# TensorE adds every own term of layer 0, and two groups of layer 1's node loads move ahead of the last chunk's stores, in a two-layer graph kernel

## The chip, the core and the metric

The kernel runs on one core of one Trainium2 chip. The metric is the device time of one execution in microseconds; the kernel before takes 4531.06 us, the median of three executions (4528.36, 4531.06, 4538.78).

## What is computed

12500 nodes with 256 features, 200000 edges sorted by target. Layer 0 is an attention layer with four heads of 16, followed by one gradient step; layer 1 averages over the neighbours. Each is followed by a residual and a layer norm.

```python
ZU = einsum('nd,kdr->knr', Z, U)
logits = (ZU[:, src] * ZU[:, dst]).sum(-1) / sqrt(R)
alpha = segment_softmax(logits, dst)
agg = segment_sum(alpha[..., None] * ZU[:, src], dst)
Z_half = 0.5 * Z + 0.5 * einsum('k,knr,kdr->nd', softmax(head_w), agg, U)
residual = Z_half - (Z_half @ Dmat.T) @ Dmat
x1 = layernorm(x + relu(Z_half + 0.5 * residual @ Dmat - 0.05))

agg1 = segment_mean(x1[src], dst)
out = layernorm(x1 + relu(agg1 @ W_l.T + b_l + x1 @ W_r.T) + x1)
```

Everything that is linear in a node's own features is one matrix product of that node; the kernel calls it the node's own term. The rest of layer 0's node step is the aggregate times a small matrix `G` (64 x 256).

## The kernel before

The nodes are 98 blocks of 128, in 14 groups of `GB` = 7 blocks. The edges are laid out as 128 partitions of 1564 columns, in 46 chunks of `C` = 34 columns.

Layer 0 walks the chunks: GpSimd (POOL) gathers one column of rows by one indirect DMA (L559), VectorE (DVE) forms the running sums, and ScalarE (ACT) and the SyncE queue (SP) move results to memory. In the background TensorE (PE) computes all own terms and stores them to `own[0]`. When the last chunk is done, a short mend joins runs of equal targets that cross partitions: POOL gathers into `got` (L559), DVE and ACT work on small tiles, POOL scatters `got` back (L599, in layer 1 L639).

Then come the node groups of layer 0, between the two layers. TensorE first runs 18 warm-up products (`warm_up`, L811). For a group g, POOL gathers its 7 blocks of sums (`node_gathers`), DVE scales them (`scale`, L1299 to L1315), and TensorE (`dense`) turns the 7 blocks (L788), ACT copies them (L970), and TensorE makes the outputs of the four pairs of blocks, q = 0 to 3 (the last "pair" is one block): an identity product that puts the own term `yg` into the accumulator (L798) and the product with `G` (L800). In the pair q = `BY_DVE` = 1 the own term is not put in by TensorE: DVE adds it in place in the accumulator (L1339) and waits for that through `own_added`. DVE then takes each pair with a maximum (L1342), which adds the residual and the relu together, and goes on with the statistics (L1360, L1367); ACT normalizes one group later (L940, L947) and stores `x1` (L956, L957). SP loads own terms (L461) and `x` (L364, L365) four groups ahead. POOL starts the gathers of layer 1 when all of `x1` is stored.

Layer 1 sums the gathered rows of each chunk in running sums: POOL gathers 34 columns (33 in every third chunk), DVE starts a chunk when its first `CA` = 24 columns have landed (L1407), ACT copies the sums back to the gather's buffer, slot c mod 3 (L998), and SP stores the chunk in two parts (L493 after 24 columns, L496 at the end). SP's queue is in program order: what waits at its head holds everything behind it. After the last chunk comes layer 1's mend (gather L559, DVE L1435, scatter L639), and then the 14 node groups of layer 1 as in layer 0, with the loads of the first four groups (`node_in`, u = 0 to 3) into the buffers of slots 1 and 2 once those chunks are stored. In the code, the order of these at the end of layer 1 on SP is:

```python
for k in range(S1 * NG, NCH - 2):
    store_rows1(k // S1, k % S1)
...
for u in range(2):
    node_in(1, 0, u)
for k in range(NCH - 2, NCH):
    store_rows1(k // S1, k % S1)
...
for u in range(2, NX):
    node_in(1, 0, u)
```

The change touches `dense` and `combine` (the own term of q = 1), the semaphore `own_added`, and this piece of SP's program.

Of the kernel before, what the change touches and what calls it, by code (L numbers as in the profile page):

```python
# [48 lines left out]
def gnn_kernel(nc, x, src, dst, U, Dmat, head_w, W_l, b_l, W_r, out):  # L49
# [8 lines left out]
    GN = GB * P  # L58
    NQ = -(-GB // 2)
    PAIRS = [range(2 * q, min(2 * q + 2, GB)) for q in range(NQ)]  # L60
    BY_DVE = 1
    NP = NB * P
    TAIL = N - (NB - 1) * P
    C = 34
    NCH = 46
# [31 lines left out]
    with ExitStack() as ctx:  # L97
# [6 lines left out]
        def sem(name):  # L104
            return ctx.enter_context(nc.semaphore(name))

        def sems(name, n):
            return [sem(f"{name}{i}") for i in range(n)]
# [179 lines left out]

        n_gathered = slot_sems("n_gathered"); n_loaded = [sems(f"n_loaded{layer}_", NX) for layer in range(2)]; n_stored = slot_sems("n_stored")

        agg_step = sem("agg_step"); own_added = sem("own_added"); n_idx = sems("n_idx", 2); n_scaled = sem("n_scaled"); n_turned = sems("n_turned", 2)
        n_copied = sems("n_copied", 2); n_made = sems("n_made", 2); n_taken = sems("n_taken", 2)
        n_summed = sems("n_summed", 2); n_stats = sems("n_stats", 2); n_mv = sems("n_mv", 2)
        n_std = sems("n_std", 2); n_inv = sems("n_inv", 2); n_rstd = sems("n_rstd", 2); n_normed = sems("n_normed", 2)
# [39 lines left out]
        def _(sp):  # L334
# [176 lines left out]
            with sp.Fori(0, NG - 1) as i:  # L511
                rows1_round(i)
            rows1_round(NG - 1, last_background=True)
            for k in range(S1 * NG, NCH - 2):
                store_rows1(k // S1, k % S1)
            sp.wait_ge(bg_stored[1], 16 * NG)
            sp.wait_ge(r_stored[1], 32 * (NCH // S1))
            for u in range(2):
                node_in(1, 0, u)
            for k in range(NCH - 2, NCH):  # L520
                store_rows1(k // S1, k % S1)
            sp.wait_ge(r_stored[2], 32 * (NCH // S1))
            for u in range(2, NX):
                node_in(1, 0, u)
            more_nodes(1)
            for s in range(2):
                sp.wait_ge(n_stored[1][s], 32 * (NG // 2))
# [119 lines left out]
        def _(pe):  # L647
# [125 lines left out]
            def dense(layer):  # L773
                parts = 1 if layer == 0 else KD
                width = F if layer == 0 else P

                def body(t, u):
                    g, s = NX * t + u, u % 2
                    pe.wait_ge(n_scaled if layer == 0 else n_gathered[1][s],
                               g + 1 if layer == 0 else 16 * GB * (2 * t + u // 2 + 1))  # L780

                    for q in range(NQ):
                        wait(pe, n_copied[layer], NQ * (g - 1) + q + 1)
                        pe.sem_inc(gate, 1)
                        of = aggn[s] if layer == 0 else ng1[s]
                        for j, b in enumerate(PAIRS[q]):
                            for k in range(parts):
                                mm = pe.transpose(T_of[q][0:width, j, k * P:(k + 1) * P],  # L788
                                                  of[:, b, k * width:(k + 1) * width], ident[:, :])
                        mm.then_inc(n_turned[layer], 1)  # L790
                    for q in range(NQ):
                        wait(pe, n_taken[layer], NQ * (g - 1) + q + 1)
                        if layer == 0 and q == 0:
                            pe.wait_ge(n_loaded[layer][u], 48 * (t + 1))
                        pe.wait_ge(n_copied[layer], NQ * g + q + 1)
                        for j, b in enumerate(PAIRS[q]):
                            if layer == 0 and q != BY_DVE:
                                pe.matmul(O_of[q][:, j, :], ident[:, :], yg[u][:, b, :], start=True, stop=False)  # L798
                            for k in range(parts):
                                mm = pe.matmul(O_of[q][:, j, :], turned[q][0:width, j, k * P:(k + 1) * P],  # L800
                                               G[:, :] if layer == 0 else WT[:, 0, k, :],
                                               start=((layer == 1 or q == BY_DVE) and k == 0), stop=(k == parts - 1))
                        mm.then_inc(n_made[layer], 1)

                node_groups_of(pe, body)
# [205 lines left out]
        def _(dve):  # L1011
# [316 lines left out]
            def combine(layer, t, u):  # L1328
                g, s = NX * t + u, u % 2
                there = not (isinstance(t, int) and g == 0)  # L1330
                dve.wait_ge(n_loaded[layer][u], 48 * (t + 1))
                wait(dve, n_normed[layer], g - 1)
                for q in range(NQ + 1):
                    if q < NQ:
                        dve.wait_ge(n_made[layer], NQ * g + q + 1)
                        pair = slice(2 * q, 2 * q + len(PAIRS[q]))
                        if layer == 0 and q == BY_DVE:
                            o = O_of[q][:, 0:len(PAIRS[q]), :]
                            dve.tensor_tensor(o, o, yg[u][:, pair, :], ALU.add).then_inc(own_added, 1)  # L1339
                            dve.wait_ge(own_added, g + 1)  # L1340
                        if layer == 0:
                            dve.tensor_tensor(hg[s][:, pair, :], O_of[q][:, 0:len(PAIRS[q]), :],  # L1342
                                              xn[u][:, pair, :], ALU.max).then_inc(n_taken[0], 1)
                        else:

                            for j, b in enumerate(PAIRS[q]):
                                ins = dve.scalar_tensor_tensor(out=yg[u][:, b, :], in0=O_of[q][:, j, :],  # L1347
                                                               scalar=inv[:, bass.ds(g * GB + b, 1)],
                                                               in1=yg[u][:, b, :], op0=ALU.mult, op1=ALU.add)
                            ins.then_inc(n_taken[1], 1)  # L1350
                            dve.wait_ge(n_taken[1], NQ * g + q + 1)
                            dve.scalar_tensor_tensor(out=hg[s][:, pair, :], in0=xn[u][:, pair, :], scalar=2.0,  # L1352
                                                     in1=yg[u][:, pair, :], op0=ALU.mult, op1=ALU.max
                                                     ).then_inc(n_summed[1], 1)
                    if q == 1 and there:
                        finish_stats(layer, g - 1, 1 - s)
                    if q > 0:
                        dve.wait_ge(n_taken[0] if layer == 0 else n_summed[1], NQ * g + q)
                        for b in PAIRS[q - 1]:
                            dve.bn_stats(stats[s][:, b, :], hg[s][:, b, :]).then_inc(n_stats[layer], 1)  # L1360
                dve.wait_ge(n_stats[layer], GB * (g + 1))
                if layer == 0:
                    dve.sem_inc(n_summed[0], NQ)
                else:
                    dve.sem_inc(gate, 1)
                for b in range(GB):
                    dve.bn_aggr(mv[s][:, b, :], stats[s][:, b, :]).then_inc(n_mv[layer], 1)  # L1367
# [106 lines left out]
```

## Time and profile before

| | |
|---|---|
| median of three executions | 4531.06 us |
| the profiled execution, its own time | 4548.04 us |
| its span in the trace | 4545.9 us |
| mean granted TensorE clock | 0.549 of full speed |
| node groups of layer 0 | about 2254 to 2410 us of the span |
| chunks of layer 1 | about 2422 to 4368 us |
| node groups of layer 1 | about 4388 us to the end |

Times in rows are microseconds from the start of the span unless marked ns. A row of the timeline has the start, the duration, the engine, the line of the code, the operation with what it writes and reads, how many instructions the row merges, and in brackets how long the engine stood idle before it and what ended that; "issue" means that nothing in the profile held it. PEld is TensorE's weight load. A 32-bit product appears as two instructions. The granted clock is a share of 2.4 GHz: 1.00 is 2.4 GHz, 0.50 is 1.2 GHz. The profiled execution is 2.1 us longer than its span, and 17.0 us longer than the median.

### The profile page before, as it was taken

To read this page: it belongs to the slowest core of one execution; us is meant where nothing else is said; L and a number is where in the kernel's file an instruction comes from. 1 tells how busy PE (TensorE), PEld (TensorE's weight loads), DVE (VectorE), ACT (ScalarE), POOL (GpSimd) and SP (SyncE) were. 2 spreads that over 40 slices of the span, in tenths; PEclk is the share of its full clock that TensorE was granted. 3 is DMA by queue.
4 is the path that set the end of the run, shared out by engine and by line. 5 is a ranking of instruction groups with operands and counts; after the bars stand their busy time and mean duration, and the time that the engine had idled before them with its cause. 6 is when DMAs were issued, how large, how long until landed. Compare 5 with 4: busy or idle time off the path is not lost. (4 is left out here: it accounts for less than half of the span.)

```text
span 4545.9 us, 42018 instructions
## 1 busy us (share of the span) xinstructions
PE 929.0 (20%) x3091; PEld 612.3 (13%) x3091; DVE 2283.0 (50%) x9500; ACT 783.3 (17%) x1430; POOL 3311.1 (73%) x3504
## 2 busy tenths in 40 slices
PE   7301112111112000000194211122222221112027
PEld 6301101001001000000052100111111110011026
DVE  2107656666565665566573443344343344334348
ACT  2001101001001000000042222222222222222125
POOL 6677777777777777777565777777777777777755
PEclk6555555556556555555576555555555555555569
DMA  9803243333333322223284666666666666666768
GB/s 345 318 27 122 86 132 96 97 121 97 108 110 96 108 80 89 80 80 119 87 262 142 221 207 232 240 240 240 240 220 221 220 212 205 228 240 232 255 221 319
DMA packets 343366, 795.21 MB, mean 175 GB/s; under 512 B 90534, under 2 KB 231051, under 8 KB 313604
## 3 DMA queue, kind: packets, MB, share of 16 engines
q1 hardware_dynamic: 164706, 380.87, 23.5%
q0 software_dynamic: 138064, 277.00, 20.1%
q10 hardware_dynamic: 40274, 134.62, 7.6%
q14 instruction: 312, 2.56, 0.2%
q8 instruction: 10, 0.16, 0.0%
HBM read 420.40 MB, written 371.83 MB: 174 GB/s over the span
## 5 line engine op out<-in xcount | busy, mean ns | idle before, releaser
L559 POOL DMA_INDIRECT sb_big<-x,sb_idx x1549 | 1464.6, 945 | 512.2 <-issue 471.8
L559 POOL DMA_INDIRECT sb_big<-zu_rows,sb_idx x1542 | 1455.9, 944 | 482.6 <-issue 469.6
L1407 DVE SCALAR_TENSOR_TENSOR ps_V<-ps_V,sb_keepc,sb_big 128x256 f32<-128x256 f32 x1518 | 747.7, 493 | 132.5 <-ACT sb_big L998 79.1
L998 ACT COPY sb_big<-ps_V 128x1024 f32<-128x1024 f32 (+1 forms) x414 | 399.5, 966 | 1289.0 <-DVE ps_V L1407 1286.3
L741 PE MATMUL ps_T<-sb_ident,sb_xg 128*128 128x128 f32 x392 | 114.4, 390 | 2409.4 <-ACT sb_tileT L877 1248.4
L1407 DVE SCALAR_TENSOR_TENSOR ps_V<-ps_E,sb_keepc,sb_big 128x256 f32<-128x256 f32 x46 | 22.7, 492 | 1020.5 <-DMA sb_big<-x,sb_idx 980.8
L741 PEld LDWEIGHTS ps_T<-sb_ident,sb_xg 128*128 128x128 f32 x392 | 71.9, 200 | 2467.4 <-ACT sb_tileT L877 1259.6
L1162 DVE TENSOR_TENSOR_SCAN ps_V<-ps_V,sb_big 128x34 f32<-128x34 f32 x2944 | 355.4, 206 | 10.0 <-issue 10.0
L1213 DVE TENSOR_TENSOR_SCAN sb_big<-ps_E,sb_big 128x34 f32<-128x34 f32 x2944 | 355.3, 202 | 1.6
L1170 DVE TENSOR_TENSOR sb_big<-ps_V,sb_big 128x2176 f32<-128x2176 f32 x46 | 111.5, 2423 | 390.6 <-DMA sb_big<-zu_rows,sb_idx 390.6
L559 POOL DMA_INDIRECT sb_hn<-rows,sb_nidx x196 | 189.5, 967 | 69.2 <-issue 52.7
L898 ACT ACTIVATE sb_ex_sb<-ps_E 128x136 f32<-128x136 f32 x46 | 13.0, 283 | 1138.7 <-DVE ps_E L1191 1138.7
L752 PE MATMUL ps_O<-sb_WT,sb_tileT 128*128 128x256 f32 x392 | 203.3, 674 | 0.0
L764 PE MATMUL ps_T<-sb_ident,sb_scratch 128*64 128x128 f32 x4 | 1.1, 422 | 780.8 <-DVE sb_scratch L1244 780.8
L752 PE MATMUL ps_O<-sb_M,sb_tileT 128*128 128x256 f32 x392 | 132.6, 469 | 29.2 <-ACT sb_hn L883 26.5
L1154 DVE COPY ps_V<-sb_keep 128x34 f32 (+1 forms) x46 | 9.2, 199 | 254.8 <-DMA sb_big<-z_at_start 223.7
L559 POOL DMA_INDIRECT sb_hn<-in_dst_dram,sb_frow_i x98 | 95.9, 979 | 50.0 <-issue 29.6
L1196 DVE TENSOR_TENSOR sb_big<-sb_big,ps_E 128x2176 f32<-128x2176 f32 x46 | 111.4, 2422 | 35.1 <-ACT ps_E L901 35.1
L752 PEld LDWEIGHTS ps_O<-sb_WT,sb_tileT 128*128 128x128 f32 x392 | 115.0, 324 | 81.0 <-ACT sb_tileT L877 45.2
L749 PE MATMUL ps_O<-sb_bias,sb_ones_row 1*128 1x256 f32 x196 | 119.0, 707 | 8.9 <-ACT sb_hn L883 6.5
L584 POOL DMA_INDIRECT z_at_start<-sb_big,sb_scat_i x98 | 95.0, 969 | 31.9 <-issue 31.9
L1172 DVE TENSOR_REDUCE sb_logit<-sb_big 128x136 f32<-128x2176 f32 x46 | 111.4, 2421 | 1.6
(237 smaller groups left out, 1838.0 us busy)
## 6 DMA issues: line engine op xcount, KB each, us to landing
rows<-sb_big SPq DMA_DIRECT2D x46, 3072.0 KB, 10.6
rows<-sb_big SPq DMA_DIRECT2D x46, 1280.0 KB, 13.6
rows<-sb_big ACTq DMA_DIRECT2D x46, 1224.0 KB, 5.4
z_at_start<-sb_big ACTq DMA_DIRECT2D x46, 1088.0 KB, 9.6
sb_big<-z_at_start SPq DMA_DIRECT2D x46, 1088.0 KB, 6.4
sb_zx<-zu_rows SPq DMA_DIRECT2D x2816, 0.2 KB
sb_big<-x SPq DMA_DIRECT2D x1920, 1.0 KB
sb_xg<-in_x_dram SPq DMA_DIRECT2D x36, 768.0 KB, 6.4
```

The costliest lines, as they stand in the source:

```text
L559: pool.indirect_dma_start(to, None, table, bass.IndirectOffsetOnAxis(ap=index.bitcast(U32), axis=0), **more).then_inc(done, 16)
L584: pool.indirect_dma_start(z_at_start, bass.IndirectOffsetOnAxis(ap=scat_i[:, b:b + 1].bitcast(U32), axis=0), zu[:, b, :], None).then_inc(z ...
L741: mm = pe.transpose(T[0][:, k * P:(k + 1) * P], xg[0][:, b, k * P:(k + 1) * P], ident[:, :])
L749: pe.matmul(o, ones_row[:, :], bias[:, :], start=True, stop=False)
L752: mm = pe.matmul(o, tileT[m % 2][:, k * P:(k + 1) * P], right_of[:, k, :], start=(layer == 0 and k == 0), stop=(k == KD - 1))
L998: act.copy(slot1[s][:, cols, :], V0[:, first_word:first_word + width].rearrange("p (c f) -> p c f", f=D)).then_inc(col_copied, 1)
L1162: ins = dve.tensor_tensor_scan(zd_full[:, :, f], kp_ps, zd[s][:, :, f], 0.0, ALU.mult, ALU.add)
L1170: dve.tensor_tensor(zd[s], zd_full, zs[s], ALU.mult).then_inc(product_done, 1)
L1172: dve.tensor_reduce(logit[:, :, :].rearrange("p h c -> p c h"), zd[s].rearrange("p c (h r) -> p c h r", r=R), AX_X, ALU.add).then_inc(zd_u ...
L1196: dve.tensor_tensor(zs4, zs4, wide, ALU.mult).then_inc(weighted, 1)
L1213: ins = dve.tensor_tensor_scan(row0[s][:, :, f], ex[:, 0, f // R, :], zs[s][:, :, f], 0.0, ALU.mult, ALU.add)
L1407: dve.scalar_tensor_tensor(out=sums_at(j), in0=before, scalar=keepc[:, j:j + 1], in1=slot1[s][:, j, :], op0=ALU.mult, op1=ALU.add).then_in ...
```

## The change

TensorE puts in the own term of every pair, q = 1 included; DVE's addition, its semaphore and its wait go. On SP, the loads of the node groups u = 2 and 3 of layer 1 stand between the stores of chunk 44 and the stores of chunk 45, behind a wait for chunk 44's stores; before they stood behind the stores of chunk 45.

```diff
-    BY_DVE = 1
...
             for k in range(S1 * NG, NCH):
                 store_rows1(k // S1, k % S1)
+                if k == NCH - 3:
+                    sp.wait_ge(bg_stored[1], 16 * NG)
+                    sp.wait_ge(r_stored[1], 32 * (NCH // S1))
+                    for u in range(2):
+                        node_in(1, 0, u)
+                elif k == NCH - 2:
+                    sp.wait_ge(r_stored[2], 32 * (NCH // S1))
+                    for u in range(2, NX):
+                        node_in(1, 0, u)
...
-                            if layer == 0 and q != BY_DVE:
+                            if layer == 0:
                                 pe.matmul(O_of[q][:, j, :], ident[:, :], yg[u][:, b, :], start=True, stop=False)
...
-                                               start=((layer == 1 or q == BY_DVE) and k == 0), stop=(k == parts - 1))
+                                               start=(layer == 1 and k == 0), stop=(k == parts - 1))
...
-                        if layer == 0 and q == BY_DVE:
-                            o = O_of[q][:, 0:len(PAIRS[q]), :]
-                            dve.tensor_tensor(o, o, yg[u][:, pair, :], ALU.add).then_inc(own_added, 1)
-                            dve.wait_ge(own_added, g + 1)
```

TensorE, one node group of layer 0, from its seven turns (into `T0`, `E0` and `V0`) to the last output; `ps_O` holds pair 0, `ps_V` the others. Before:

```order
L788 MATMUL ps_V<-sb_ident,sb_big 64x128 x3
L798 MATMUL ps_O<-sb_big,sb_ident 128x256
L800 MATMUL ps_O<-sb_G,sb_big 128x256
L798 MATMUL ps_O<-sb_big,sb_ident 128x256
L800 MATMUL ps_O<-sb_G,sb_big 128x256
L800 MATMUL ps_V<-sb_G,sb_big 128x256 x2
L798 MATMUL ps_V<-sb_big,sb_ident 128x256
L800 MATMUL ps_V<-sb_G,sb_big 128x256
```

Now (all lines of the code below the removed constant have moved up by one):

```order
L787 MATMUL ps_V<-sb_ident,sb_big 64x128 x3
L797 MATMUL ps_O<-sb_big,sb_ident 128x256
L799 MATMUL ps_O<-sb_G,sb_big 128x256
L797 MATMUL ps_O<-sb_big,sb_ident 128x256
L799 MATMUL ps_O<-sb_G,sb_big 128x256
L797 MATMUL ps_V<-sb_big,sb_ident 128x256
L799 MATMUL ps_V<-sb_G,sb_big 128x256
L797 MATMUL ps_V<-sb_big,sb_ident 128x256
L799 MATMUL ps_V<-sb_G,sb_big 128x256
```

The two products with `G` of pair 1, which stood next to each other, each have an identity product ahead of them now.

SP, the stores of chunks 44 and 45 (L493 and L496, two parts each) and behind them the loads of group 2 (L461 own term, L364 and L365 `x1`; the same three for group 3 follow). Before:

```order
L493 DMA rows<-sb_big 128x6144 [waits col_copied]
L496 DMA rows<-sb_big 128x2560 [waits col_copied]
L493 DMA rows<-sb_big 128x6144 [waits col_copied]
L496 DMA rows<-sb_big 128x2560 [waits col_copied]
L461 DMA sb_big<-own 128x7x256 [waits r_stored2]
L364 DMA sb_big<-x 128x6x256
L365 DMA sb_big<-x 128x256
```

Now, with the loads of both groups:

```order
L492 DMA rows<-sb_big 128x6144 [waits col_copied]
L495 DMA rows<-sb_big 128x2560 [waits col_copied]
L460 DMA sb_big<-own 128x7x256 [waits r_stored2]
L363 DMA sb_big<-x 128x6x256
L364 DMA sb_big<-x 128x256
L460 DMA sb_big<-own 128x7x256
L363 DMA sb_big<-x 128x6x256
L364 DMA sb_big<-x 128x256
L492 DMA rows<-sb_big 128x6144 [waits col_copied]
L495 DMA rows<-sb_big 128x2560 [waits col_copied]
```

The six loads of the groups 2 and 3 with their wait for chunk 44's stores now precede the two stores of chunk 45.

## Rows read from the trace of the kernel before

**Rows 1.** One stretch: length; busy PE, PEld, DVE, ACT, POOL; granted clock, DMA share, GB/s.
```profile
2254.00:2410.00 156.00, 151.27 (x470) 78.91 (x470) 101.67 (x350) 70.28 (x162) 92.65 (x98) 0.84 0.66 212
```

**Rows 2.** Timeline of PE, group 0 of layer 0, at full clock.
```profile
2271.20 0.38 PE L788 MATMUL ps_T<-sb_ident,sb_big 128*64 128x128 f32 x2
...
2272.12 0.67 PE L798 MATMUL ps_O<-sb_big,sb_ident 128*128 128x256 f32 x2
...
2273.98 0.70 PE L800 MATMUL ps_O<-sb_G,sb_big 64*128 64x256 f32 x2
...
2275.47 0.70 PE L798 MATMUL ps_V<-sb_big,sb_ident 128*128 128x256 f32 x2
...
2279.24 0.41 PE L788 MATMUL ps_T<-sb_ident,sb_big 128*64 128x128 f32 x2
```

**Rows 3.** Timeline of POOL: first gather of the stage, then the last of group 4.
```profile
2254.95 0.97 POOL L559 DMA_INDIRECT sb_hn<-rows,sb_nidx  x1 [2.09 <-DMA rows<-sb_scratch,sb_end_i]
...
2297.49 0.94 POOL L559 DMA_INDIRECT sb_hn<-rows,sb_nidx  x1 [0.30 <-issue]
```

**Rows 4.** Timeline of PE: first turns of groups 4, 8, 10, 11 and 13.
```profile
2304.95 0.61 PE L788 MATMUL ps_T<-sb_ident,sb_big 128*64 128x128 f32 x2 [1.35 <-DVE sb_big L1315]
...
2340.93 0.38 PE L788 MATMUL ps_T<-sb_ident,sb_big 128*64 128x128 f32 x2 [1.65 <-DVE sb_big L1315]
...
2369.30 0.63 PE L788 MATMUL ps_T<-sb_ident,sb_big 128*64 128x128 f32 x2
...
2383.84 0.63 PE L788 MATMUL ps_T<-sb_ident,sb_big 128*64 128x128 f32 x2
...
2401.22 0.41 PE L788 MATMUL ps_T<-sb_ident,sb_big 128*64 128x128 f32 x2
```

**Rows 5.** Two stretches of the same stage, columns as in rows 1.
```profile
2305.00:2310.00 5.00, 5.00 (x17) 3.12 (x18) 4.93 (x14) 3.69 (x10) 3.78 (x5) 0.67 1.08 382
...
2345.00:2385.00 40.00, 40.00 (x87) 20.66 (x87) 23.69 (x82) 13.84 (x33) 24.54 (x26) 0.50 0.77 244
```

**Rows 6.** Timeline of DVE at the end of the stage.
```profile
2406.88 0.69 DVE L1339 TENSOR_TENSOR ps_V<-ps_V,sb_big 128x512 f32<-128x512 f32 x1
...
2411.96 0.58 DVE L1367 BATCH_NORM_AGGREGATE sb_mv<-sb_stats 128x2 f32<-128x6 f32 x7
```

**Rows 7.** Timeline of SP around the last stores of layer 1.
```profile
4284.40 0.34 SPq L493 DMA_DIRECT2D rows<-sb_big  x1
...
4299.86 0.40 SPq L461 DMA_DIRECT2D sb_big<-own  x1
...
4323.50 0.36 SPq L493 DMA_DIRECT2D rows<-sb_big  x1
...
4368.40 1.26 SPq L461 DMA_DIRECT2D sb_big<-own  x1
```

**Rows 8.** Timeline of DVE: first sums of chunks 44 and 45, layer 1's mend.
```profile
4309.27 0.49 DVE L1407 SCALAR_TENSOR_TENSOR ps_V<-ps_E,sb_keepc,sb_big 128x256 f32<-128x256 f32 x1 [20.64 <-DMA sb_big<-x,sb_idx]
...
4348.41 0.49 DVE L1407 SCALAR_TENSOR_TENSOR ps_V<-ps_E,sb_keepc,sb_big 128x256 f32<-128x256 f32 x1 [20.60 <-DMA sb_big<-x,sb_idx]
...
4383.10 0.42 DVE L1435 TENSOR_TENSOR sb_scratch<-sb_scratch,ps_E 128x256 f32<-128x256 f32 x1 [12.43 <-DMA sb_scratch<-rows,sb_end_i]
```

**Rows 9.** Timeline of POOL in layer 1's mend: gather, scatter, first node gather.
```profile
4377.04 1.01 POOL L559 DMA_INDIRECT sb_scratch<-rows,sb_end_i  x1 [17.98 <-DMA rows<-sb_big]
...
4384.42 1.02 POOL L639 DMA_INDIRECT rows<-sb_scratch,sb_end_i  x1 [6.37 <-DVEq L1436]
...
4388.22 0.96 POOL L559 DMA_INDIRECT sb_hn<-rows,sb_nidx  x1 [2.78 <-DMA rows<-sb_scratch,sb_end_i]
```

**Rows 10.** Timeline of POOL and DVE in layer 0's mend.
```profile
2245.89 1.02 POOL L559 DMA_INDIRECT sb_scratch<-rows,sb_end_i  x1 [25.13 <-DVE sb_scratch L1260]
...
2248.44 0.19 DVE L1271 COPY sb_scratch<-sb_scratch 128x64 f32<-128x64 f32 x1 [2.46 <-DMA sb_scratch<-rows,sb_end_i]
...
2251.83 1.03 POOL L599 DMA_INDIRECT rows<-sb_scratch,sb_end_i  x1 [4.92 <-DVE sb_scratch L1288]
```

More of the change, by code:

```diff
@@ L289, in gnn_kernel @@
         n_gathered = slot_sems("n_gathered"); n_loaded = [sems(f"n_loaded{layer}_", NX) for layer in range(2)]; n_stored = slot_sems("n_stored")
-        agg_step = sem("agg_step"); own_added = sem("own_added"); n_idx = sems("n_idx", 2); n_scaled = sem("n_scaled"); n_turned = sems("n_turned", 2)
+        agg_step = sem("agg_step"); n_idx = sems("n_idx", 2); n_scaled = sem("n_scaled"); n_turned = sems("n_turned", 2)
         n_copied = sems("n_copied", 2); n_made = sems("n_made", 2); n_taken = sems("n_taken", 2)
@@ L513, in _ @@
             rows1_round(NG - 1, last_background=True)
-            for k in range(S1 * NG, NCH - 2):
+            for k in range(S1 * NG, NCH):
                 store_rows1(k // S1, k % S1)
[L516 to L524, printed above, removed]
+                if k == NCH - 3:
[7 more added lines that the diff above has]
+                        node_in(1, 0, u)
             more_nodes(1)
```

## The prediction

> **What bounds the kernel now.** I read the page first, for the stages, then cut the span at the two places that the change touches, then followed each engine there in the timeline.
>
> The first place is the node groups of layer 0. In that stretch TensorE is busy 151.27 of 156 us, DVE 101.67, POOL 92.65, and the granted clock is 0.84 on average [rows 1]. So TensorE looks like the bound, but the timeline shows two regimes. At full clock (1.00, 2.4 GHz) a group takes TensorE 2279.24 - 2271.20 = 8.04 us [rows 2]. POOL needs more: from its first gather to the last of group 4 lie 34 steps in 42.54 us, 1.251 us each, so 7 x 1.251 = 8.76 us for a group [rows 3]. At full clock TensorE therefore runs into POOL: it stood idle 1.35 us before group 4 and 1.65 us before group 8, for the scaled sums [rows 4]. After both waits the granted clock fell: it averages 0.67 in the 5 us from 2305, and 0.50 (1.2 GHz) in all of 2345 to 2385, with TensorE busy throughout [rows 5]. At that level a group takes 2383.84 - 2369.30 = 14.54 us [rows 4] and TensorE alone is the bound.
>
> The second place is the end of layer 1. There the chain runs over POOL's gathers, DVE's sums of the last chunk, the chunk's stores, the mend and the first node gathers [rows 8, 9].
>
> **What the profiled execution paid for the clock.** The last gather of the stage would be issued at 2254.95 + 97 x 1.251 = 2376.3 had POOL never been held; TensorE's group 4 began 7.5 us after its last gather was issued [rows 3, 4]. So without the slow stretch group 13 begins near 2383.8 and ends 8.04 later, at 2391.8. It really began at 2401.22 [rows 4], so it ended at 2409.3. The stretch cost 17.5 us.
>
> **The change on TensorE.** Each of 14 groups gets two identity products more, 28 in all (each is two instructions in the trace). An identity product and a product with `G` in turn take (2279.24 - 2275.47) / 6 = 0.628 us each; the two products with `G` of pair 1, which stand next to each other, take 2275.47 - 2273.98 - 0.63 = 0.86 us together [rows 2]. The change pulls them apart, so pair 1 becomes four products in turn: 4 x 0.628 = 2.51 instead of 0.86, that is 1.65 us more. The whole group then takes 8.04 + 1.65 = 9.69 us.
>
> The Trainium skill (TensorE: Matmul & The Clock Gate, Part 2) says that TensorE pulls a weight load ahead of matmuls in flight where the row groups don't conflict or the load goes to the background buffer, so that weights load while the matmul before runs. By that the two added products would cost only what neighbours cost, 0.86 us in all; the rows for pairs 0, 2 and 3 speak against it here, and it is the third rival below.
>
> 9.69 us is above POOL's 8.76. So TensorE becomes the bound at full clock too, and it no longer waits for gathers: group 4 would begin at 2271.20 + 4 x 9.69 = 2310.0, 5 us after its sums were ready [rows 4], and the margin grows by about 0.9 us a group. With no idle time before it, the two falls of the clock go: I take full clock for all 14 groups. TensorE ends at 2271.20 + 14 x 9.69 = 2406.9, 2.4 us before the 2409.3 of the profiled execution. So the added work (14 x 1.65 = 23.1 us) eats the slow stretch and the waits.
>
> **The change on DVE.** The 14 additions of 0.69 us [rows 6] go, with the wait behind each. DVE is busy two thirds of the stage [rows 1], so 13 of them are hidden. Behind the last product DVE now ends at 2412.5 [rows 6], 3.2 us after TensorE; the last addition delayed the maxima behind it, and I count its 0.7 us once. What stands behind DVE, ACT's normalization and the store on which POOL's first gather of layer 1 waits, is unchanged. Sum of the stage: -2.4 - 0.7 = -3.1 us against the profiled execution, and -3.1 + 17.5 = +14.4 us against one whose clock did not fall.
>
> **The change on SP.** Chunk 43's stores began at 4284.40 and had landed at 4299.86, when SP issued the loads behind them [rows 7]. Chunk 44's began at 4323.50, so by the same 15.5 us the moved loads start near 4339.0, and SP is done with issuing them long before the stores of chunk 45 are due. They meet the gathers of chunk 45 instead. What that costs shows in chunk 44, which met the loads of groups 0 and 1: its gathers began 34 x 1.25 = 42.5 us before those of chunk 45, but its first sum only 4348.41 - 4309.27 = 39.1 us before [rows 3, 8]. So the loads held chunk 44 up by 3.4 us; its loads began 9.4 us before that first sum, those of chunk 45 would begin 9.4 before too. Chunk 44 could afford it, since the next gathers were still to come. Behind chunk 45 everything waits: +3.4 us.
>
> In return the loads no longer run beside the mend. They were issued from 4368.40 [rows 7], and the mend's gather took 4383.10 - 4377.04 = 6.06 us to DVE [rows 8, 9], its scatter 4388.22 - 4384.42 = 3.80 to the next gather [rows 9]; in layer 0's mend, with no such loads, these are 2.55 and 3.12 [rows 3, 10]. That gives back 3.5 + 0.7 = 4.2 us. Net -0.8; the ends are -4.2 (chunk 45 isn't held up) and +3.4 (nothing comes back). The loads themselves are early enough either way, since groups 2 and 3 are used long after.
>
> **The sum.** Against the profiled execution, 4548.0 - 3.1 - 0.8 = 4544.1. But its median sister runs took 4531.1, 17.0 less, nearly the 17.5 that the slow stretch cost. Against an execution without that stretch the change is +14.4 - 0.8 = +13.6. How much the ordinary executions lose to the clock, no row shows: between 0 and 17.5. If their other stages equal the profiled one's, the median lost 0.5; if profiling slows the rest, more. I take 3.5, two short falls like the one at 2305, where about 3.4 us at 0.50 lose some 1.7 [rows 5]. Forecast: 4531.1 + 13.6 - 3.5 = **4541.2 us**, slower by 0.22%. A measurement of this kernel tells 0.2% from no change, so slower begins at 4540.1 and faster ends at 4522.0.
>
> **Rivals.**
> - *The ordinary executions lose what the profiled one lost.* Then TensorE's steady work buys back as much as it adds: 4531.1 - 3.1 - 0.8 = 4527.2, not slower. It decides as soon as an ordinary execution loses over 4.6 us to the clock. For it: both long waits in the trace were followed by a fall [rows 4, 5]. Against it: the 17.0 us that the median is shorter. Chance 0.20.
> - *The clock falls in the changed kernel all the same.* Pair 1 in turn costs more at 1.2 GHz too, so a group takes at least 14.54 + 1.65 = 16.2 us; three such groups instead of 9.69 add 20 us: 4561. For it: busy TensorE stayed at 0.50 for 40 us [rows 5]. Against it: both falls stood behind waits that now go. Chance 0.06.
> - *The added weight loads are hidden.* A group takes 8.04 + 0.86 = 8.90 us, just above POOL; TensorE ends at 2395.8, 4 us after an unfallen stage of now, and DVE follows 0.7 closer: 4531.1 + 3.3 - 0.8 - 3.5 = 4530.1, no change. Against it: alternating products take 0.63 us in every pair that has them [rows 2]. Chance 0.05. By the rule of the Trainium skill above, this is how it would come out.
> - *The loads don't hold chunk 45 up*, or cost twice as much: 4537.8 to 4544.6. Chance 0.09.
>
> **How the numbers follow.** The forecast has 0.60; its own range, 4534 to 4549, comes from 0 to 10 us lost to the clock, and two thirds of it lie above 4540.1: 0.40 slower, 0.20 same. The first rival gives 0.16 same and 0.04 faster, the second 0.06 slower, the third 0.04 same and 0.01 faster, the last 0.06 same, 0.02 slower and 0.01 faster. Sum: slower 0.48, same 0.46, faster 0.06. The range 4527 to 4550 takes in the first rival and leaves out the second.
>
> **What would show it.** Right: in the node groups of layer 0 the granted clock stays 1.00 from the warm-up on, first turns stand 9.7 us apart with no idle time before them, and POOL waits for DVE instead; the stage's last statistics end near 2409.4, if the stage starts at the same time. The first sums of chunks 44 and 45 stand some 42.5 us apart, not 39.1, and the mend's gather reaches DVE in some 2.6 us. Wrong: first turns 8.9 apart, a clock of 0.50 in that stage, idle time before groups, or stores of chunk 45 that SP issues late. If the plain time is near 4527 while the trace shows all this, the step that failed is the 3.5 us.

## The result and the profile after

| | before | after |
|---|---|---|
| median, 8 executions each | 4530.94 us | 4542.97 us |
| lowest to highest | 4527.78 to 4538.78 | 4539.35 to 4549.80 |
| the profiled execution, its own time | 4548.04 us | 4539.35 us |
| its span | 4545.9 us | 4537.2 us |
| first node gather of layer 0 to first gather of layer 1 | 167.77 us | 164.30 us |
| chunk 44's first sum to the first node gather of layer 1 | 78.95 us | 77.32 us |

The ratio is 1.0023, with an interval of 1.0014 to 1.0032: slower by 12.0 us. The forecast was 4541.2, in the range 4527 to 4550: slower, as forecast. The two profiled executions stand the other way round: the changed kernel's is 8.7 us *shorter*. A comparison of these two profiles alone would have told the wrong sign.

**The node groups of layer 0.** The stretch of the changed kernel that answers to [rows 1], then the one that answers to the slow part of [rows 5], columns as there:

```profile
2251.00:2407.00 156.00, 153.18 (x526) 75.20 (x526) 96.30 (x348) 71.66 (x167) 93.07 (x98) 0.99 0.67 213
...
2345.00:2385.00 40.00, 40.00 (x146) 19.89 (x145) 28.82 (x105) 21.81 (x50) 23.80 (x25) 1.00 0.84 273
```

TensorE is busy without a break again, but at a granted clock of 1.00, where before had 0.50 for 40 us; in these 40 us 146 matmul instructions run where before had 87. Its timeline, group 0 and the start of group 1, then the start of group 13 and the last product:

```profile
2268.52 0.38 PE L787 MATMUL ps_T<-sb_ident,sb_big 128*64 128x128 f32 x2
...
2271.94 0.70 PE L797 MATMUL ps_V<-sb_big,sb_ident 128*128 128x256 f32 x2
2272.57 0.70 PE L799 MATMUL ps_V<-sb_G,sb_big 64*128 64x256 f32 x2
2273.19 0.70 PE L797 MATMUL ps_V<-sb_big,sb_ident 128*128 128x256 f32 x2
...
2278.21 0.41 PE L787 MATMUL ps_T<-sb_ident,sb_big 128*64 128x128 f32 x2
...
2394.78 0.41 PE L787 MATMUL ps_T<-sb_ident,sb_big 128*64 128x128 f32 x2
...
2403.86 0.70 PE L799 MATMUL ps_V<-sb_G,sb_big 64*128 64x256 f32 x2
```

Pair 1 now alternates like the others, with 0.63 us from product to product. No row between these starts has a bracket: TensorE waits for nothing. From group 0 to group 13 are 2394.78 - 2268.52 = 126.26 us, 9.71 us for each of 13 groups (forecast 9.69). It is POOL that is held now. On its timeline this is its longest wait among the groups, for DVE to scale the sums of the buffer that it wants, and then its first gather of layer 1:

```profile
2351.88 0.95 POOL L558 DMA_INDIRECT sb_hn<-rows,sb_nidx  x1 [2.28 <-DVE sb_big L1314]
...
2416.21 0.94 POOL L558 DMA_INDIRECT sb_big<-x,sb_idx  x1 [37.01 <-DMA x<-sb_big]
```

DVE at the end of the stage, answering to [rows 6]:

```profile
2404.61 0.41 DVE L1337 TENSOR_TENSOR sb_hn<-ps_V,sb_xg 128x256 f32<-128x256 f32 x1
...
2406.15 0.57 DVE L1362 BATCH_NORM_AGGREGATE sb_mv<-sb_stats 128x2 f32<-128x6 f32 x7
```

**The end of layer 1.** SP, answering to [rows 7]: chunk 44's stores, the moved loads, the two parts of chunk 45's stores. Then DVE (first sums of chunks 44 and 45, the mend) and POOL (gather, scatter, first node gather), answering to [rows 8, 9]:

```profile
4316.91 0.36 SPq L492 DMA_DIRECT2D rows<-sb_big  x1
...
4332.00 0.39 SPq L460 DMA_DIRECT2D sb_big<-own  x1
...
4359.84 0.35 SPq L492 DMA_DIRECT2D rows<-sb_big  x1
4364.77 0.34 SPq L495 DMA_DIRECT2D rows<-sb_big  x1
```

```profile
4302.68 0.49 DVE L1402 SCALAR_TENSOR_TENSOR ps_V<-ps_E,sb_keepc,sb_big 128x256 f32<-128x256 f32 x1 [20.73 <-DMA sb_big<-x,sb_idx]
4345.18 0.49 DVE L1402 SCALAR_TENSOR_TENSOR ps_V<-ps_E,sb_keepc,sb_big 128x256 f32<-128x256 f32 x1 [24.04 <-DMA sb_big<-x,sb_idx]
4375.38 0.42 DVE L1430 TENSOR_TENSOR sb_scratch<-sb_scratch,ps_E 128x256 f32<-128x256 f32 x1 [7.96 <-DMA sb_scratch<-rows,sb_end_i]
```

```profile
4372.46 1.01 POOL L558 DMA_INDIRECT sb_scratch<-rows,sb_end_i  x1 [20.10 <-DMA rows<-sb_big]
4376.70 1.02 POOL L638 DMA_INDIRECT rows<-sb_scratch,sb_end_i  x1 [3.23 <-DVEq L1431]
4380.00 0.96 POOL L558 DMA_INDIRECT sb_hn<-rows,sb_nidx  x1 [2.27 <-DMA rows<-sb_scratch,sb_end_i]
```

The moved loads start 15.1 us after chunk 44's first store (forecast 15.5), and chunk 45's first sum comes 42.50 us after chunk 44's, not 39.14: held up by 3.36 (forecast 3.4). The mend's gather reaches DVE in 2.92 us, not 6.06, and from the scatter to the next gather it is 3.30, not 3.80.

**Where the 8.7 us between the two spans lie.** 3.04 stand ahead of the first node gather of layer 0, in work that the change doesn't touch (2254.95 against 2251.91); 3.47 in the stage; 0.08 in layer 1's chunks up to chunk 44; 1.63 at the end of layer 1; 0.48 in the last stage.

### The profile page after: what moved, and what is told of

Same layout as the page of the kernel before. It is cut to its first block and busy times, and to the rows that moved or that the text cites. A ratio compares the mean times of both kernels' runs of the same rounds, so it can differ in the third digit from the quotient of the medians.

```text
span 4537.2 us, 42116 instructions
## 1 busy us (share of the span) xinstructions
PE 932.3 (21%) x3147; PEld 609.6 (13%) x3147; DVE 2275.1 (50%) x9486; ACT 782.1 (17%) x1430; POOL 3310.4 (73%) x3504
```

## The experiments

The question that the forecast left open was what an ordinary execution of the kernel before loses to the clock. So I looked at the kernel before once more, ran the two parts of the change apart, and tested the price of the added products and the loads by themselves.

**The kernel before, a second profiled execution.** No edit.

> The kernel before once more, for a second trace of its clock. Theory (an ordinary execution loses 0 to 6 us to the clock between the layers): group 13 begins 112 to 120 us after group 0 (112.6 with no fall, 130.0 in the first trace), time within 4526 to 4540. Rival (every execution loses what the first trace lost, and profiling adds 17 us): 128 to 132 us, time in the profile near 4548.

Its time was 4530.2 us, with a span of 4528.1: near the median of the first set of runs, 4530.94, but 5.3 us under the 4535.5 that the kernel before took on the chip of this run. POOL's first node gather of layer 0 and first gather of layer 1, then TensorE's group 8, then two stretches (columns as in [rows 1]):

```profile
2254.79 0.97 POOL L559 DMA_INDIRECT sb_hn<-rows,sb_nidx  x1 [2.08 <-DMA rows<-sb_scratch,sb_end_i]
...
2404.70 0.94 POOL L559 DMA_INDIRECT sb_big<-x,sb_idx  x1 [27.03 <-DMA x<-sb_big]
```

```profile
2340.45 0.60 PE L788 MATMUL ps_T<-sb_ident,sb_big 128*64 128x128 f32 x2 [1.75 <-DVE sb_big L1315]
```

```profile
2339.00:2344.00 5.00, 3.55 (x12) 2.09 (x12) 4.68 (x13) 3.43 (x8) 3.78 (x5) 0.66 1.06 372
...
2345.00:2385.00 40.00, 39.35 (x154) 21.37 (x152) 34.96 (x126) 25.21 (x58) 25.05 (x26) 1.00 0.86 282
```

The same group, at the same place, again began after an idle gap (1.75 us), and the clock fell again, but it was back at 1.00 within a few us; in the first trace it stayed at 0.50 for 40 us [rows 4, 5]. The stage took 149.91 us, not 167.77: the slow stretch cost 17.9 us (the prediction worked out 17.5). So the profile adds nothing that shows, and an execution near the first set's median can be one that pays almost nothing to the clock. It says nothing of the 5.3 us between this execution and the median of its own chip.

**Only the own terms on TensorE, SP as before.** From the changed kernel:

```diff
-            for k in range(S1 * NG, NCH):
+            for k in range(S1 * NG, NCH - 2):
                 store_rows1(k // S1, k % S1)
-                if k == NCH - 3:
...
+            for k in range(NCH - 2, NCH):
+                store_rows1(k // S1, k % S1)
+            sp.wait_ge(r_stored[2], 32 * (NCH // S1))
+            for u in range(2, NX):
+                node_in(1, 0, u)
```

> TensorE puts in all own terms; SP's order at the end of layer 1 is as before. Theory (TensorE's period of 9.7 us against POOL's 8.76 makes the loss; the loads' move gives back 1.6): first turns 9.7 us apart at full clock, first sums of chunks 44 and 45 39.1 us apart, mend's gather 6.1 us; time 4543.0 + 1.6 = 4544.6, 1.003 times before. Rival (the moved loads made the loss, the own terms are neutral): about 4531, no change from before.

4543.52 us against 4535.5 of the kernel before on that chip, ratio 1.0017 (1.0004 to 1.0030). The first turns were 9.71 us apart, the clock 1.00 through the groups, the stage 164.24 us, that is 14.3 more than the 149.91 above. The stretch that answers to [rows 1]:

```profile
2254.00:2410.00 156.00, 153.10 (x526) 75.16 (x526) 96.42 (x348) 71.60 (x167) 93.00 (x98) 0.99 0.67 213
```

The slowdown is this part's.

**Only the new order on SP, DVE's addition kept.** From the changed kernel:

```diff
+    BY_DVE = 1
...
-                            if layer == 0:
+                            if layer == 0 and q != BY_DVE:
                                 pe.matmul(O_of[q][:, j, :], ident[:, :], yg[u][:, b, :], start=True, stop=False)
...
+                        if layer == 0 and q == BY_DVE:
+                            o = O_of[q][:, 0:len(PAIRS[q]), :]
+                            dve.tensor_tensor(o, o, yg[u][:, pair, :], ALU.add).then_inc(own_added, 1)
+                            dve.wait_ge(own_added, g + 1)
```

> The loads of groups 2 and 3 move ahead of chunk 45's stores; DVE adds the own term of pair 1 as before. Theory: first sums of chunks 44 and 45 42.5 us apart, from chunk 45's first sum to the mend's gather 27.3 us instead of 28.6, the mend's gather 2.9 instead of 6.1, its scatter 3.3 instead of 3.8; first node gather of layer 1 1.6 us earlier after chunk 44's first sum; time 4530.9 - 1.6 = 4529.3. Rival (the moved loads made the loss): about 4543.

4534.28 us against 4535.5, ratio 0.9994 (0.9980 to 1.0009): no difference that can be told in the plain time, which scatters more than this part is worth. (The 4529.3 expected started from the first set's 4530.94; on this chip before took 4535.5.) The trace tells it; DVE's first sums of chunks 44 and 45, then POOL's mend gather and first node gather:

```profile
4306.64 0.49 DVE L1407 SCALAR_TENSOR_TENSOR ps_V<-ps_E,sb_keepc,sb_big 128x256 f32<-128x256 f32 x1 [20.86 <-DMA sb_big<-x,sb_idx]
4348.80 0.49 DVE L1407 SCALAR_TENSOR_TENSOR ps_V<-ps_E,sb_keepc,sb_big 128x256 f32<-128x256 f32 x1 [23.70 <-DMA sb_big<-x,sb_idx]
```

```profile
4376.06 1.01 POOL L559 DMA_INDIRECT sb_scratch<-rows,sb_end_i  x1 [19.84 <-DMA rows<-sb_big]
...
4383.55 0.96 POOL L559 DMA_INDIRECT sb_hn<-rows,sb_nidx  x1 [2.28 <-DMA rows<-sb_scratch,sb_end_i]
```

42.16 us between the chunks (39.06 in the second trace of before), 76.91 us from chunk 44's first sum to the first node gather (78.88): a gain of 2.0. Layer 0 in this trace is that of the kernel before, and its clock fell late, around group 10; TensorE's start of group 10 and first identity product, then a stretch behind them:

```profile
2359.92 0.38 PE L788 MATMUL ps_T<-sb_ident,sb_big 128*64 128x128 f32 x2 [0.58 <-DVE sb_big L1315]
...
2361.73 1.13 PE L798 MATMUL ps_O<-sb_big,sb_ident 128*128 128x256 f32 x2 [0.89 <-ACT sb_big L970]
```

```profile
2362.00:2385.00 23.00, 23.00 (x48) 11.63 (x48) 15.74 (x55) 10.46 (x23) 13.23 (x14) 0.50 0.75 252
```

A third trace with DVE's addition, a third cost: this stage took 163.52 us.

**Is it the alternation? One wide identity product per pair.** From the changed kernel:

```diff
+                        if layer == 0:
+                            n, b0 = len(PAIRS[q]), PAIRS[q][0]
+                            pe.matmul(O_of[q][:, 0:n, :], ident[:, :], yg[u][:, b0:b0 + n, :], start=True, stop=False)
                         for j, b in enumerate(PAIRS[q]):
-                            if layer == 0:
-                                pe.matmul(O_of[q][:, j, :], ident[:, :], yg[u][:, b, :], start=True, stop=False)
...
-                                               start=(layer == 1 and k == 0), stop=(k == parts - 1))
+                                               start=(layer == 1 and k == 0),
+                                               stop=(k == parts - 1 and (layer == 1 or b == PAIRS[q][-1])))
```

> The changed kernel, but the own terms of a pair are put in by one identity product of 512 columns ahead of the pair's two products with G, so that weights of different height take turns 7 times a group instead of 13. The columns that TensorE streams are the same. Theory (a change of weights costs 0.63 - 0.43 = 0.2 us that its neighbour of the same kind doesn't pay): 7 changes at 0.63 and 7 products' worth at 0.43 give 0.92 + 4.4 + 3.0 = 8.3 us a group, under POOL's 8.76, so POOL is the bound again, TensorE waits up to 0.5 us a group, the stage is 13 x 0.95 = 12 us shorter than in the changed kernel: about 4531, if the clock holds. Rival (TensorE is slow by its columns, 9.7 us whatever the order): about 4543.

4529.52 us against 4535.5, ratio 0.9978 (0.9966 to 0.9990). TensorE, one group from its first turn to the next group's, then a stretch of the stage (columns as in [rows 1]):

```profile
2304.27 0.41 PE L787 MATMUL ps_T<-sb_ident,sb_big 128*64 128x128 f32 x2
...
2305.22 1.13 PE L797 MATMUL ps_O<-sb_big,sb_ident 128*128 128x512 f32 x2
2306.28 1.13 PE L800 MATMUL ps_O<-sb_G,sb_big 64*128 64x256 f32 x4
2307.33 1.13 PE L797 MATMUL ps_V<-sb_big,sb_ident 128*128 128x512 f32 x2
...
2312.82 0.41 PE L787 MATMUL ps_T<-sb_ident,sb_big 128*64 128x128 f32 x2
```

```profile
2270.00:2380.00 110.00, 108.56 (x370) 52.86 (x368) 81.97 (x304) 62.99 (x146) 80.91 (x85) 1.00 0.87 279
```

TensorE puts in every own term here too, column for column the work of the changed kernel, and a group takes 8.5 us (8.3 expected), not 9.71. A pair changes between the two kinds of weights twice instead of four times; the last "pair", one block, twice in both. That is 8 changes for 14 (the expectation's 7 and 13 leave out the change from the last product to the next turns, whose weights have 128 rows), and (9.71 - 8.5) / 6 = 0.20 us for one change. The stage takes 150.22 us, as long as that of before without a long fall of the clock, and 14.1 less than the changed kernel's.

**Is it the height of the weights?** In the changed kernel the second product takes 128 rows in place of 64.

```diff
-                                mm = pe.matmul(O_of[q][:, j, :], turned[q][0:width, j, k * P:(k + 1) * P],
-                                               G[:, :] if layer == 0 else WT[:, 0, k, :],
+                                mm = pe.matmul(O_of[q][:, j, :], turned[q][0:P, j, k * P:(k + 1) * P],
+                                               M[:, 0, :] if layer == 0 else WT[:, 0, k, :],
```

> The changed kernel, except that layer 0's second product takes all 128 rows of the turned tile and of another 128-row table in place of the 64 rows of each; layer 0's node values are then not the reference's, and the time is read for the product alone. Theory (0.628 us for a 256-column product in place of 0.43 is paid where weights of 128 rows and of 64 rows alternate): all products come at 0.43, a group is 14 x 0.43 + 1.0 = 7.0 us of TensorE, GpSimd's 8.76 sets the pace, TensorE idles up to 1.7 us per group and the clock may fall again: first turns 8.7 to 8.8 us apart where it does not, median 4529 to 4536. Rival (it is the change of the operands' kind, or the opening of a group of sums, whatever the rows): 9.7 us per group, clock 1.00, median 4543.

4529.54 us against 4536.83 of the kernel before on that chip, ratio 0.9978 (0.9966 to 0.9991). The weight loads (PEld) of this kernel, then its products, then the weight loads of the changed kernel, where the identity (128 rows) and the turned tile of the product with `G` (64 rows) alternate as weights:

```profile
2276.76 0.41 PEld L797 LDWEIGHTS ps_V<-sb_big,sb_ident 128*128 128x128 f32 x2
2277.19 0.41 PEld L799 LDWEIGHTS ps_V<-sb_M,sb_big 128*128 128x128 f32 x2
```

```profile
2276.97 0.60 PE L797 MATMUL ps_V<-sb_big,sb_ident 128*128 128x256 f32 x2
2277.40 0.59 PE L799 MATMUL ps_V<-sb_M,sb_big 128*128 128x256 f32 x2
```

```profile
2309.01 0.29 PEld L799 LDWEIGHTS ps_O<-sb_G,sb_big 64*128 64x128 f32 x2 [0.33 <-issue]
2309.64 0.30 PEld L797 LDWEIGHTS ps_O<-sb_big,sb_ident 128*128 128x128 f32 x2 [0.33 <-issue]
```

With one height the products follow each other at 0.43 us, though the weights and the streamed operand still change each time, and the loads run without a gap. With two heights the loads pause 0.33 us ahead of each pair, and a product takes 0.63. From group 0 to group 1 TensorE needs 7.05 us here (2274.24 to 2281.29): (9.71 - 7.05) / 14 = 0.19 us for each change of height that is gone, as in the grouped kernel. What the added products cost beyond their own 0.43 us is the change of height.

**No idle time for TensorE, DVE's addition kept.** In the kernel before, two needless products ahead of each group.

```diff
+                    for k in range(2 if layer == 0 else 0):
+                        pe.matmul(T[0][:, 0:2 * P], ident[:, :], M[:, k, :], start=True, stop=True)
                     pe.wait_ge(n_scaled if layer == 0 else n_gathered[1][s],
```

> Before, with two needless 256-column products by TensorE ahead of each node group of layer 0 (their result is overwritten), so that it has no idle time there: 8.04 + 2 x 0.43 = 8.9 us per group, over GpSimd's 8.76. Theory (the spread of before's times, 4528 to 4556, is the clock that falls after TensorE's idle gaps among these groups; the executions without it run at 4528 to 4535): granted clock 1.00 in all the groups' stretches, the first turns 8.9 us apart, group 0 to 13 in 116 us (before: 111 without a fall, 126 and 130 with), median 4533 to 4535, nothing above 4545. Rival (the falls have another cause than idle gaps, or are drawn by chance): the clock falls in some executions here too, times from 4530 to 4555 as before, median 4537 to 4540.

4537.22 us against 4536.83, ratio 1.0009 (0.9996 to 1.0023). In its trace TensorE is busy from the warm-up on, at full clock:

```profile
2261.00:2391.00 130.00, 129.81 (x481) 72.47 (x479) 92.63 (x321) 62.79 (x146) 91.98 (x97) 0.99 0.77 239
```

Group 0 to 12 are 2277.56 to 2385.56, 9.0 us each, and the stage takes 157.17 us, 7.3 more than one of before in which the clock hardly fell; yet the median is before's. The theory missed twice: the median was to be 4533 to 4535, and nothing above 4545, where two of 12 executions lay (4546.64 and 4566.95). The plain times alone are those of the rival. But each execution has a mean granted clock of its own, and it was 0.556 and 0.553 in these two, 0.552 to 0.554 in the other ten: no sign of a long fall, which took the mean to 0.549 in the first trace of before (0.552 in the second). In before, on the same chip, the five executions above 4545 had 0.547 to 0.550, and 26 of the other 30 had 0.550 or more. So a low mean clock goes with before's long times, and something else, which no trace here shows, scatters the times too.

**One of the two late loads behind the mend.** From the kernel before, so with DVE's addition.

```diff
-            for k in range(NCH - 2, NCH):
-                store_rows1(k // S1, k % S1)
+            store_rows1((NCH - 2) // S1, (NCH - 2) % S1)
             sp.wait_ge(r_stored[2], 32 * (NCH // S1))
-            for u in range(2, NX):
-                node_in(1, 0, u)
+            sp.wait_ge(col_copied, (NCH - 1) * NGC + 1)
+            node_in(1, 0, 2)
+            store_rows1((NCH - 1) // S1, (NCH - 1) % S1)
+            sp.wait_ge(mend_dma, 64)
+            node_in(1, 0, 3)
```

> Before's layer 0; on SP only one of the two late loads (node group 3) stands ahead of the last chunk's stores, and it waits for that chunk's first copy; the load of node group 4 is issued after the mend's gather has landed. Theory (what held chunk 45 up in the changed kernel is the loads beside its row gathers, and what held the mend up before is the loads beside the mend's gather): the first sums of chunks 44 and 45 are 39.1 us apart again (not 42.2 to 42.5), the mend's gather lands in about 2.9 us (not 6.06), its scatter to the first node gather takes 3.3 (not 3.8), chunk 45's first sum to the mend's gather 27.3 to 28.6: chunk 44's first sum to the first node gather about 73.8 to 75 us where before has 78.9 and the changed kernel 77.3. Time 4 to 5 us under before's own on the same chip, beside before's usual scatter: median about 4529 to 4531 where before's is 4534 to 4535. Rival (the late loads are needed where they were: groups 3 and 4 of the last stage become late): the stretch shrinks as said but the last stage, 157.7 us, grows by as much, and the time is before's.

4530.88 us (median) against 4536.83; the comparison's ratio is 0.9993 (0.9984 to 1.0001), so the plain times alone don't tell it from before. DVE's first sums, then POOL's mend:

```profile
4297.80 0.49 DVE L1409 SCALAR_TENSOR_TENSOR ps_V<-ps_E,sb_keepc,sb_big 128x256 f32<-128x256 f32 x1 [21.00 <-DMA sb_big<-x,sb_idx]
4336.56 0.49 DVE L1409 SCALAR_TENSOR_TENSOR ps_V<-ps_E,sb_keepc,sb_big 128x256 f32<-128x256 f32 x1 [20.11 <-DMA sb_big<-x,sb_idx]
```

```profile
4364.43 1.01 POOL L561 DMA_INDIRECT sb_scratch<-rows,sb_end_i  x1 [17.18 <-DMA rows<-sb_big]
4368.66 1.02 POOL L641 DMA_INDIRECT rows<-sb_scratch,sb_end_i  x1 [3.21 <-DVEq L1438]
4371.94 0.96 POOL L561 DMA_INDIRECT sb_hn<-rows,sb_nidx  x1 [2.26 <-DMA rows<-sb_scratch,sb_end_i]
```

Chunk 45 is not held up (38.76 us behind chunk 44), the mend is not either, and chunk 44's first sum to the first node gather takes 74.14 us: 4.8 less than before, as expected. Taking the loads away from the chunk brings back what they cost it, so they were the cause on both sides. In its trace the last stage was 1.7 us longer than in the first trace of before; in the same order with the grouped products, below, it was 157.73 and 158.15, and over all traces it goes from 157.20 to 159.92, so no lasting cost shows there.

**Both gains together.** The grouped products with this order on SP; on two chips, on the second beside the grouped kernel and the changed one.

> The grouped own terms (one 512-column product with the identity per pair, then the pair's two G products: 8.5 us per group) with the SP order of the run before this one. Theory: both gains add. Node groups of layer 0 at 8.5 to 8.8 us, the granted clock 1.00 through the groups, chunk 44's first sum to the first node gather 74 to 75 us (grouped: 76.96): about 4526 to 4527.5, against grouped's 4529.5. Rival (the last stage takes the SP gain back): 4529.5.

> The grouped kernel once more, beside grouped_late and the changed kernel on one chip. Theory: 8.5 us per group, granted clock 1.00 in the groups, chunk 44's first sum to the first node gather 77.0 us; 12 to 14 us under the changed kernel (13 groups x 1.21 us = 15.7 less what GpSimd's 8.76 and the shorter idle at the end give back). Rival (grouped was fast on its chip by chance): within 8 us of the changed kernel.

> Grouped with one of the two late loads behind the mend. Theory: chunk 44's first sum to the first node gather 73.6 us where grouped has 77.0, and the last stage no longer: median 3 us under grouped on the same chip. Rival (the last stage takes it back): within 1 us of grouped.

> The changed kernel once more, on the chip of the two runs before. Theory: 9.71 us per group, granted clock 1.00 in the groups, so a stage of 164.3 us where before has 149.9 without a fall of the clock; median 4542 to 4545, no time under 4537, and 6 to 12 us over before, whose median moves with the share of its executions in which the clock falls. Rival (the changed kernel loses to the clock as before does): granted clock under 1.00 among the groups of this profile.

| kernel | median | ratio to before on that chip |
|---|---|---|
| grouped, late loads (first chip) | 4528.53 us | 0.9982 (0.9973 to 0.9991) |
| grouped (second chip) | 4530.51 us | 0.9994 (0.9981 to 1.0007) |
| grouped, late loads (second chip) | 4526.90 us | 0.9977 (0.9966 to 0.9988) |
| the changed kernel (second chip) | 4545.37 us | 1.0021 (1.0010 to 1.0031) |

On the second chip the kernel before took 4535.23. The combination is 18.5 us under the changed kernel and 8.3 under before. The late loads are worth 3.6 of that (forecast 3), the grouping 14.9 (forecast 12 to 14). On the first chip the combination missed its 4526 to 4527.5 by 1 us, and the changed kernel's 4545.37 is just over the 4542 to 4545 expected. The grouped kernel's ratio was less sure on this chip than on the other, with one execution at 4551.

## Why the prediction was right

- **The price of a group** held: 8.04 + 1.65 = 9.69 forecast, 9.71 measured, in three traces. The cause behind the 0.63 us is now shown: a change between 64 and 128 rows of weights, 0.20 us each.
- **TensorE becomes the bound, the idle gaps and the falls of the clock go**: shown. In the traces of the changed kernel, of its TensorE part alone and of its second profiled execution no group waits, and the granted clock is 1.00 from 5 us into the stage to TensorE's last product.
- **The stage**: -3.47 us against -3.1 forecast. TensorE's last product ends 1.7 us earlier in the stage (2.4 forecast; group 0 began 0.4 later), DVE is 1.1 us closer behind it (0.7), and what follows DVE 0.7 shorter (0 forecast). Against an execution without a long fall it is 164.30 - 149.91 = +14.4, as forecast.
- **SP**: -1.63 us against -0.8, in the changed kernel; -2.0 where this part ran alone. Holding chunk 45 up cost 3.36 (3.4 forecast), and the mend without the loads gave back 3.14 + 0.50 (3.5 + 0.7). The term left out was the landing of the last stores. The last rows of SP and POOL ahead of the mend, in the second trace of before:

```profile
4350.17 0.34 SPq L496 DMA_DIRECT2D rows<-sb_big  x1
```

```profile
4359.24 1.01 POOL L559 DMA_INDIRECT sb_scratch<-rows,sb_end_i  x1 [18.07 <-DMA rows<-sb_big]
```

  From the last store's issue to the mend's gather are 9.07 us there, with the loads issued right behind the store, and 4372.46 - 4364.77 = 7.69 in the changed kernel, with none. So it is in every trace: 9.0 to 9.1 us in the four with loads right behind the store, 7.7 in the nine without. The 1.4 us were to be had from the difference of a transfer with and without company, as the other two were.
- **The 3.5 us** that ordinary executions lose to the clock was the weakest step, a value chosen between 0 and 17.5. By the traces the change costs 14.4 - 1.6 = 12.8 us against an execution with one brief fall, and 12.0 were measured on the first set, which leaves 0.8 for the clock there. The 3.5 was 2.7 too much and the SP gain 0.8 too little, so part of the error cancelled: that the forecast of +10.1 came within 2 us of +12.0 is in part luck. On the chips of the later runs the cost was 8.0 (TensorE's part alone) and 10.1 (the changed kernel), and the medians of before were 4535.2 to 4536.8, some 5 us above the first set's. There the executions of before with a mean granted clock of 0.549 or less (22 of 93) have medians 10 to 11.5 us above those with 0.551 or more: a lower clock goes with a longer time. But those with 0.551 or more still have medians of 4534.1 to 4535.2, so long falls are the smaller part of the 5 us; what the rest is stays open.
- **First rival** (ordinary executions lose what the profiled one lost): fell with the second trace of before. Its mechanism is real, though: in an execution with the long fall the change does buy back what it adds, and the two profiles show just that.
- **Second rival** (the clock falls all the same): not seen in three traces.
- **Third rival** (the added weight loads are hidden): fell for this change, 9.71 and not 8.90. The Trainium skill (TensorE: Matmul & The Clock Gate, Part 2) says that weights load ahead while the matmul before runs, where row groups don't conflict or the background buffer is the target, and that a load's time goes by its columns and not by its rows. The weight loads of the runs agree on the time of a load (0.188 us for 128 rows, 0.184 for 64, the medians in the changed kernel). On hiding they agree where neighbours have one height (0.43 us per product) and not where heights alternate (0.63): the 0.20 us more is about the time of one load, so I read it as a load that nothing covers; no row shows that by itself.
- **Fourth rival** (the loads don't hold chunk 45 up, or cost twice): fell; 3.36 us measured, and gone when the loads are moved away.

What stays open is why one fall of the clock ends after a few us and another after 40, with TensorE busy all the while in the long one. Idle gaps come before every fall that the traces of these stages show (1.35 to 2.68 us ahead of a group's turns, or 0.58 and 0.89 shortly after each other), and the four traces without idle gaps have no fall; nor have the four grouped ones, with gaps of up to 0.72 us. But gaps of 2.07 and 2.13 us in the kernel with equal heights had none behind them, so a gap alone does not decide it.

## What to carry to other kernels

Before an engine's work is moved onto TensorE, price it from neighbours in the same order as it will have: here a product cost 0.43 us beside its like and 0.63 between weights of another height, and putting like beside like made the same work fit under the next bound. Where a clock or another shared state can fall by chance, a single profile is one draw; look at a second one of the same kernel, or compare the stage with the plain times, before its gaps are counted as gain. A transfer that is "early enough" can still be paid by what runs beside it: ask on which side of the chain its company is free.

## What the runs showed of the hardware that was not expected

- 32-bit products with 64-row and 128-row weights in turn cost 0.20 us per change of height; with equal heights, and different weights each time, nothing.
- The granted clock, once fallen, stayed at 0.50 for at least 40 us [rows 5] and at least 23 us with TensorE busy throughout, and for under 5 us in another execution of the same program at the same place: 17.9 us of difference in one stage.
- From the last store's issue to the gather that waits for it are 7.7 us, and 9.0 to 9.1 when loads were issued right behind the store.
